# Expert 0 as one block of 144 columns, gathered by one-hot products

### Which function is being tuned?

```python
x = x + tanh(g_xattn) * attend(layernorm(x), ctx)      # gelu(h @ ctx.T) @ ctx, x: 8 x 112 x 256, ctx: 8 x 375 x 256
xf = layernorm(x).reshape(896, 256)
top1 = argmax(xf @ gate_w.T + gate_b)                   # one of 8 experts for each row
for e in range(8):                                      # w1: 1024 x 256, w2: 256 x 1024, float32
    y = relu(xf @ w1[e].T + b1[e]) @ w2[e].T + b2[e]
    out += where(top1 == e, y, 0)
x = x + tanh(g_ffn) * out
```

### What does the change do?

Expert 0 becomes one block of up to 144 rows: 128, and a spill of 16 that has its own small gather and scatter (for the residual rows). All eight batches take part in its one-hot gather. ScalarE centres the rows of each batch; the inverse deviation goes into the one-hot selection. The hidden layer and the output of this block are computed transposed, with 144 moving columns, and the output is turned back with four transposes. The counts and the table products stand in front of the block's first matrix, and the last two batches are routed together. The last batch's share of the logits goes from VectorE to ScalarE. Weights of expert 2 onwards no longer wait for the gather of block 2, and those of expert 7 wait for block 0's end, because their place is used for selections.

```diff
-C = E + 1
-BLOCKS = C
+C = E
+BLOCKS = E
+SPILL = 16
+WIDE = P + SPILL
...
             sp.wait_ge(first_in[1], 16)
-            sp.wait_ge(xg_in[0], 16)
             load_expert(2)
             sp.dma_start(b2b[:, D:E * D], b2[D:E * D].partition_broadcast(P)).then_inc(b2_in[1], 16)
-            for e in range(3, E):
+            for e in range(3, E - 1):
                 load_expert(e)
+            sp.wait_ge(y_done, 1)
+            load_expert(E - 1)
...
+            def centre(b):
+                act.wait_ge(stats2_ok, b + 1)
+                act.wait_ge(xnT_done, b + 1)
+                act.activation(xn2[0:S, b, :], x2[0:S, b, X0:RAW], ACT.Identity, scale=-1.0,
+                               bias=x2[0:S, b, MEAN:MEAN + 1]).then_inc(xn2_ok, 1)
...
-                    x_share(b)
-                if b == B - 2:
-                    expert_0()
+                if b == B - 2:
+                    pick_of_0(0, 1)
+                x_share(b)
                 if b >= 1:
-                    store_x2(b - 1)
-                if b == B - 1:
-                    first_halves()
+                    if b < B - 1:
+                        store_x2(b - 1)
+                    if b == B - 2:
+                        pick_of_0(1, 1)
+                        pick_of_0(2, 1)
+                    centre(b - 1)
+            store_x2(B - 2)
+            centre(B - 1)
             store_x2(B - 1)
+            pick_of_0(3, 2)
+            xgT0_copy()
+            relu_0()
...
-            add_last_logits()
-            route(6, 1, 5)
-            rank_one(5, 3)
-            route(7, 1, 6)
-            place(7)
-            rank_one(6, 4)
-            rank_one(7, 5)
-            pick(7, 5)
-            pick(6, 4)
+            own_count(3, 3, 2)
+            rank_of(3, 3, 2)
+            dve.wait_ge(rank_ok, 2)
+            dve.wait_ge(scale_0_ok, 4)
+            for b in (4, 5):
+                pick_of_0(b, rank[0:S, b:b + 1])
+            route(6, 2, 5)
+            dve.wait_ge(scale_0_ok, 5)
+            dve.wait_ge(rk_done, 3)
+            for b in (6, 7):
+                pick_of_0(b, ranks(6)[0:S, b * C:b * C + 1])
+            own_count(6, 2, 3)
+            rank_of(6, 2, 3)
+            dve.wait_ge(rank_ok, 3)
+            for b in (6, 7):
+                pick(b)
+            place(6, 2)
...
+            def gather_0(b):
+                pe.wait_ge(xn2_ok, b + 1)
+                for k in range(KD):
+                    mm = pe.matmul(x0_ps[k][:, 0:WIDE], xn2[0:S, b, k * P:(k + 1) * P], pick_x[0:S, b, :],
+                                   start=(b == 0), stop=(b == B - 1))
+                    if b == B - 1:
+                        mm.then_inc((half_done, xgT_done)[k], 1)
...
+                        mm = pe.matmul(hT_ps[part // 2][:, part % 2 * WIDE:(part % 2 + 1) * WIDE],
+                                       w1[:, 0, n * H + part * P:n * H + (part + 1) * P], xgT0[:, n, :],
+                                       start=(n == 0), stop=(n == KD - 1))
...
+                    mm = pe.matmul(yT_ps[:, k * WIDE:(k + 1) * WIDE], w2[:, 0, part * D + k * P:part * D + (k + 1) * P],
+                                   hid0[:, part, :], start=(part == 0), stop=(part == KH - 1))
...
+            def turn_y0():
+                pe.wait_ge(yT_ok, 1)
+                for k in range(KD):
+                    pe.transpose(ys_ps[:, k * P:(k + 1) * P], yT[:, k, 0:P], ident[:])
+                for k in range(KD):
+                    mm = pe.transpose(ys_ps[0:SPILL, D + k * P:D + (k + 1) * P], yT[:, k, P:WIDE], ident[:])
+                mm.then_inc(y_done, 1)
...
-            first_half(0).then_inc(half_done, 1)
-            first_half(1).then_inc(xgT_done, 1)
             pe.wait_ge(oh_ok, 4)
             pe.wait_ge(rank_read, 1)
-            rank_sums(5, 1)
-            up(0, (0, 1))
+            rank_sums(3, 3)
+            for b in range(EARLY):
+                pe.wait_ge(pick_x_ok, b + 1)
+                gather_0(b)
+            keep_warm(3)
+            for b in (4, 5):
+                pe.wait_ge(pick_end_ok, b - 3)
+                gather_0(b)
+            keep_warm(2)
...
+            pe.matmul(of_7, tri[0:S, :], oh[0:S, 7, :], start=False, stop=True).then_inc(rk_done, 1)
+            pe.wait_ge(pick_x_ok, 4)
+            gather_0(3)
+            keep_warm(1)
+            for b in (6, 7):
+                pe.wait_ge(pick_end_ok, b - 3)
+                gather_0(b)
+            pe.wait_ge(rank_read, 3)
+            pe.matmul(cnt_ps, ones[0:S, :], cum[0:S, 6, :], start=True, stop=False)
+            pe.matmul(cnt_ps, ones[0:S, :], oh[0:S, 6, :], start=False, stop=False)
+            pe.matmul(cnt_ps, ones[0:S, :], oh[0:S, 7, :], start=False, stop=True).then_inc(cnt_done, 1)
             pe.wait_ge(placed, 1)
...
+            for b in range(B):
                 tokens(b)
+            for b in range(B):
+                mm = spill_tokens(b)
             mm.then_inc(tok0_done, 1)
...
-            up(0, range(5, KH))
+            up_0(range(KH))
             pe.wait_ge(w2_in[0], 16)
-            down(0, 0, 0, range(0, KH - 2))
+            down_0(0, range(KH))
+            down_0(1, range(0, KH // 2))
             turn_block(1, 1)
-            down(0, 0, 0, range(KH - 2, KH))
+            down_0(1, range(KH // 2, KH))
+
             up(1, range(0, KH - 2))
+            turn_y0()
             turn_block(2, 0)
             up(1, range(KH - 2, KH))
...
-            for j in range(1, E - 1):
+            for j in range(1, BLOCKS - 2):
```

More of the change, by code:

```diff
@@ L131, in gated_cross_attention_moe @@
         rank = sb("rank", [P, B])
-        is_e0 = sb("is_e0", [P, EARLY])
+        scale_0 = sb("scale_0", [P, B])
+        spill_of = sb("spill_of", [P, B])
+        cnt = sb("cnt", [P, C])
+        cnt_add = sb("cnt_add", [P, C])
         cum = sb("cum", [P, B, C], BF16)
@@ L324, in _ @@
                 std_of_x(b)
+            of_x(2)
+            std_of_x(2)
             pool.memset(ones[:], 1.0).then_inc(pool_step, 1)
@@ L354, in _ @@
             pool.memset(cum[:, 0, :], 0.0).then_inc(consts_ok, 1)
-            for b in range(2, 6):
+            pool.memset(cnt_add[:], 0.0).then_inc(pool_step, 1)
+            pool.wait_ge(pool_step, 8)
+            pool.memset(cnt_add[:, 0:1], -float(SPILL)).then_inc(consts_ok, 1)
+            for b in range(3, 6):
                 of_x(b)
                 std_of_x(b)
-            for b in range(4):
+            for b in range(3):
                 of_x2(b)
@@ L365, in _ @@
                 running_count(b)
+            of_x2(3)
             of_x2(4)
+            pick(0, 1)
+            pick(1, 1)
             running_count(4)
-            pick(0, 1)
+            pick(2, 1)
             of_x2(5)
-            pick(1, 1)
-            pick(2, 1)
             running_count(5)
             running_count(6)
+            place()
             of_x2(6)
             of_x2(7)
[L376 to L380, removed]
+            for b in range(EARLY, 6):
+                pick(b, 2)
             def gather(to, idx):
@@ L393, in _ @@
             pool.wait_ge(rows0_ok, 1)
-            for j in (1, 2, 0, *range(3, BLOCKS)):
+            for j in (1, 2, 0):
+                landed = first_in[j] if j < 2 else xg_in[0]
+                gather(xg[:, j, :], from_row0[:, j:j + 1]).then_inc(landed, 16)
+            pool.wait_ge(spill_rows_ok, 1)
+            gather(xg[:, BLOCKS + 2, :], from_row0[:, C:C + 1]).then_inc(spill_in, 16)
+            for j in range(3, BLOCKS):
                 if j >= 4:
                     pool.wait_ge(xg_in[j % 2], 16 * (j // 2 - 1))
-                landed = first_in[j] if j < 2 else xg_in[j % 2]
-                gather(xg[:, j, :], from_row0[:, j:j + 1]).then_inc(landed, 16)
+                gather(xg[:, j, :], from_row0[:, j:j + 1]).then_inc(xg_in[j % 2], 16)
             pool.wait_ge(rows_ok, 1)
@@ L482, in store_x2, with pick_of_0, xgT0_copy, relu_0 @@
                 act.dma_start(x2_dram[b * S:(b + 1) * S, :], x2[0:S, b, 0:ROW]).then_inc(x2_stored, 16)
[L484 to L491, removed]
+            def centre(b):
[3 more added lines that the diff above has]
+                               bias=x2[0:S, b, MEAN:MEAN + 1]).then_inc(xn2_ok, 1)
+            def pick_of_0(b, group):
+                act.wait_ge(scale_0_ok, group)
+                act.wait_ge(picks0_ok, b + 1)
+                act.activation(pick_x[0:S, b, :], pick_r0[0:S, b, :], ACT.Copy,
+                               scale=scale_0[0:S, b:b + 1]).then_inc(pick_x_ok, 1)
+            def xgT0_copy():
                 act.wait_ge(half_done, 1)
-                act.activation(xgT[:, 0, 0:P], xg0_ps[0][:, 0:P], ACT.Copy).then_inc(half_ok, 1)
+                act.activation(xgT0[:, 0, :], x0_ps[0][:, 0:WIDE], ACT.Copy, scale=-1.0).then_inc(half_ok, 1)
                 act.wait_ge(xgT_done, 1)
-                act.activation(xgT[:, 0, P:2 * P], xg0_ps[1][:, 0:P], ACT.Copy).then_inc(xgT_ok, 1)
```

(118 more changed lines are left out.)

235 lines of the change are left out of this document (102 added, 133 removed).

### Where does the old version spend its time?

The page is one execution under the profiler, slowest core; times in us unless marked ns, Lnnn a source line. Parts: engine busy times, 40 slices in busy tenths (PEclk is TensorE's granted clock), DMA queues, the critical chain, the costliest instruction groups (busy, mean ns, idle before and its releaser), DMA issues.

```text
span 108.8 us, 2102 instructions
## 1 busy us (share of the span) xinstructions
PE 98.6 (91%) x676; PEld 90.4 (83%) x677; DVE 53.5 (49%) x206; ACT 31.9 (29%) x98; POOL 40.0 (37%) x97
## 2 busy tenths in 40 slices
PE   5997999998996995999999999999999999999800
PEld 5986888887876893999999899899998998998600
DVE  0362787598588783898623324153223250433010
ACT  5616355554351440332304123023041230220000
POOL 3268687335376647702403473030030120300330
PEclk9999999999999999999999999999999999999998
DMA  3999999999995103699999999999991010010100
GB/s 76 328 378 395 423 431 419 410 422 405 394 420 199 54 0 98 172 382 358 397 405 401 428 405 370 418 424 428 425 409 68 6 44 0 0 40 6 48 23 31
DMA packets 6799, 28.66 MB, mean 264 GB/s; under 512 B 1150, under 2 KB 2560, under 8 KB 4737
## 3 DMA queue, kind: packets, MB, share of 16 engines
q1 hardware_dynamic: 4752, 25.40, 58.2%
q0 software_dynamic: 864, 2.12, 6.4%
q10 hardware_dynamic: 1168, 0.98, 2.8%
HBM read 26.64 MB, written 2.11 MB: 264 GB/s over the span
## 4 chain that ended last, share of the span: by engine, by line
PE 66%; DVE 12%; DMA 7%; POOL 5%; issue 4%; SPq 1%; ACT 1%; POOLq 0%; DVEq 0%
PE bank L996 26%; PE bank L1005 26%; PE bank L946 6%; PE bank L935 4%; DMA x<-in_x 4%; DMA region<-x_rows,from_row 3%; DVE x L593 2%; PE bank L978 2%; DVE stats L609 2%; DVE cand L642 1%; DVE lg L632 1%; PE bank L925 1%; POOL mv L290 1%; POOL out_rows L388 1%; DVE first L647 1%
## 5 line engine op out<-in xcount | busy, mean ns | idle before, releaser
L996 PE MATMUL bank<-region,w 128*128 128x128 f32 x288 | 34.8, 277 | 0.9 <-ACT region L493 0.9
L996 PEld LDWEIGHTS bank<-region,w 128*128 128x128 f32 x288 | 33.8, 192 | 1.4 <-ACT region L493 0.9
L1005 PE MATMUL bank<-w,region 128*128 128x256 f32 x144 | 32.6, 380 | 0.0
L1005 PEld LDWEIGHTS bank<-w,region 128*128 128x128 f32 x144 | 26.7, 191 | 3.2
L529 ACT ACTIVATE region<-bank,smalls 128x128 f32<-128x128 f32 x40 | 12.5, 363 | 40.0 <-PE bank L996 40.0
L388 POOL DMA_INDIRECT out_rows<-region,to_row x9 | 8.9, 988 | 34.6 <-DVE region L838 33.2
L822 DVE TENSOR_SCALAR region<-bank,smalls 128x128 f32<-128x128 f32 x32 | 9.6, 346 | 13.6 <-PE bank L996 13.0
L383 POOL DMA_INDIRECT region<-x_rows,from_row x9 | 9.4, 1046 | 15.3 <-DMA region<-x_rows,from_row 12.0
L838 DVE SCALAR_TENSOR_TENSOR region<-bank,tg,region 128x256 f32<-128x256 f32 (+1 forms) x9 | 4.4, 484 | 20.9 <-PE bank L1005 20.9
L935 PEld LDWEIGHTS bank<-w,region 128*128 128x128 f32 x96 | 11.8, 192 | 1.0 <-DVE w L584 0.2
L946 PE MATMUL bank<-region,w 128*112 128x272 f32 x48 | 12.4, 394 | 0.0
(11 more groups left out here) (119 smaller groups left out, 81.7 us busy)
## 6 DMA issues: line engine op xcount, KB each, us to landing
w<-in_w1t SPq DMA_DIRECT2D x8, 1024.0 KB, 21.0
w<-in_w2t SPq DMA_DIRECT2D x8, 1024.0 KB, 23.0
region<-in_ctx SPq DMA_DIRECT2D x5, 792.0 KB, 11.7
region<-in_ctx SPq DMA_DIRECT2D x3, 408.0 KB, 7.2
region<-in_ctx SPq DMA_DIRECT2D x3, 384.0 KB, 4.4
x_rows<-x ACTq DMA_DIRECT2D x8, 113.8 KB, 6.5
b2b<-in_b SPq DMA_DIRECT2D x1, 896.0 KB, 12.0
x<-in_x_rest SPq DMA_DIRECT2D x1, 670.0 KB, 6.1
```

Of the source, the lines that this page charges most:

```text
L996: mm = pe.matmul(hT_ps[k][:, part % 2 * P:(part % 2 + 1) * P], w1[:, e, n * H + part * P:n * H + (part + 1) * P], xgT[:, j % 2, n * P:(n + ...
L1005: mm = pe.matmul(y[:, 0:D], hidT[:, q, part, :], w2[:, e, part * D:(part + 1) * D], start=(part == 0), stop=(part == KH - 1))
```

### How fast was the old version?

| | before |
|---|---|
| median of 3 runs | 110.78 us (109.94 to 110.88) |
| profiled execution | 110.59 us, span 108.8 us |
| TensorE products, busy | 98.6 us (91%) |
| VectorE, busy | 53.5 us (49%) |
| ScalarE, busy | 31.9 us (29%) |
| GpSimd, busy | 40.0 us (37%) |
| clock granted to TensorE | 0.995 of full speed on average |

### What did the forecast say?

The matrix engine was taken to bound the kernel wherever it has work, with VectorE's chain setting the routing tail. Sum: 110.8 - 5.0 (one block less) + 1.8 (later table) = 107.6 us, range 106.0 to 109.6.

### Faster or slower?

Run time went down by 3.6%.

| | before | after |
|---|---|---|
| median | 110.59 us (4 runs, 109.94 to 110.88) | 106.52 us (4 runs, 105.88 to 107.21) |
| profiled execution | 110.59 us, span 108.8 us | 105.88 us, span 104.1 us |
| TensorE products, busy | 98.6 us (91%) | 95.9 us (92%) |
| VectorE, busy | 53.5 us | 51.7 us |
| ScalarE, busy | 31.9 us | 35.5 us |

The changed kernel takes 0.9641 of the time before, with a 95% interval of 0.9549 to 0.9733. The profiled span is 4.7 us shorter.

A forecast was written before the change was run, and what follows sets the result against it.

The forecast's parts named there:

- The stretch behind the table: TensorE from the end of the table products to the last product: 65.0 us before, about 60.0 after, 5.0 saved.
- The end of the table products: Routing tail on VectorE's chain: selections, more table products and ScalarE's share make the table end 1.5 to 2 us later.
- The gathering products: In the routing tail on TensorE: they replace up products that stood there, and cost little more.
- the strongest way to a slower kernel: ScalarE copies and selections in series, block 2's gather behind weight loads: 6 us lost, 112.0 us; slower over 1%: 0.07.

### Why was the prediction right, and where a step of it was not?

The main cause is one block less behind the table products (the last step of the routing, which says which row stands in which block), with their end held in place. The changed kernel has seven blocks to do behind expert 0 instead of eight, and TensorE has no slack there: with one block's two matrices multiplied twice over, the last products came 7.25 us later and one run took 113.23 us. At the first matrix of block 3, a mark that both kernels have, one block less gives 7.24 us and 2.50 us are given back: 4.74 us, and the span fell by 4.7 us. The median went from 110.59 to 106.52 us.

The 2.50 us are a balance. More work behind the table costs 2.62 us for expert 0's first matrix (4.03 us, where 1.41 stood there before), about 0.3 for its second and 0.44 for turning its output back. The table ends 0.3 us later, and a new hole of 0.25 us stands in front of block 3. Against these goes the old hole of 1.18 us in front of the turn of block 1, which is closed; small differences make up the rest. So the closed hole is a part of the gain too, but only a part: closing it alone bought nothing, as the order below shows.

**The stretch behind the table.** The forecast took 65.0 us from the end of the table products to the last product before, and about 60.0 after. Measured, it was 59.9 us (38.44 to 98.35). The term is right, and so are the parts checked: 4.03 us for the first matrix of expert 0 (4.0 forecast), a turn of block 1 that waits for nothing, and 7.24 us a block (7.32 forecast).

**The end of the table products.** This is the term that was mis-sized: 1.5 to 2 us later were forecast, 0.3 us were measured (38.12 to 38.44). The chain from the last residual (the attention's result added to the last batch) to the table did grow as forecast, from 5.14 to 6.68 us. What the forecast left out is that the last residual itself came 1.22 us earlier. Executions differ here by some tenths of a microsecond: over all traces of kernels that share this part of the program with one or the other, the table ended 0.2 to 1.0 us later than before, still less than forecast. The change also routes the first three batches one batch sooner. With that alone undone the last residual came at 33.41 instead of 31.76 us, the table ended 1.65 us later and the kernel took 107.92 us. The trace of that run shows how: GpSimd's counts waited 3.6 us for the one-hot codes with the next batches' inverse deviations behind them in its queue, ScalarE waited 2.8 us for these, and TensorE 1.5 us for the copy that came after in ScalarE's queue. With 0.3 in place of 1.8 us the forecast's own sum gives 106.1 instead of 107.6 us; the median is 106.5.

**The gathering products.** The products that gather expert 0's rows were forecast to cost little. With 20 of the 32 left out the table ended 6.70 us behind the last residual, as against 6.68, so that holds. They do something that the forecast did not see: they keep TensorE at work. Without them TensorE stood idle for 0.49, 0.93, 0.64 and 0.63 us in the tail and was busy for 1.07 and then 0.72 us of two stretches of 2 us; its granted clock fell from 1.00 to 0.50 of full speed, which is 1.2 instead of 2.4 GHz, and expert 0's first matrix took 6.5 us instead of 4.2. That run, a single one, took 107.92 us. The Trainium skill, "TensorE: Matmul & The Clock Gate", Part 1, says that the gate lets through half or all of the clock by how busy TensorE has been of late; the trace agrees, with 0.50 behind the holes and 1.00 in the changed kernel.

**The order.** Neither part of the change is a gain by itself here. Putting the old block 0's first matrix behind the table, with nine blocks kept, gave 111.38 us against 110.26: the hole of 1.18 us was filled with work that had been free in front of the table. Putting the new block's first matrix in front of the table, with eight blocks, gave 111.07 us against 110.26, so the whole gain went, where only 2 us were expected to go. That expectation counted one hole, the landing of block 1's rows. It left out that the weight loads hang on the same chain: they are issued when block 1's rows have landed, so a table that ends 4.4 us later moves the weights by as much.

**What limits it now.** Block 3's first matrix needs the weights of expert 3, where the old block 3 needed those of expert 2, one expert sooner in the queue. It starts when they land: 58.66 us in the changed kernel, with the load landed at 58.60; 63.13 and 63.03 with the first matrix in front of the table; 59.50 and 59.39 with 128 columns. Counted from the first weight load that is 15.8, 15.7 and 16.4 us, whatever TensorE had done before. With 128 instead of 144 columns TensorE saved 0.36 us in the first matrix alone, and the time did not move: 106.51 us, with a hole of 1.40 us in front of block 3. With block 3's first matrix reading weights that had landed, that hole closed and the time was 105.46 us. So in the changed kernel TensorE and the weight stream are nearly tied: the timeline shows 0.25 us of idle time at that place (54.96 with 16 products that elsewhere take 3.45 us, then 58.66). A further block taken out would probably not be worth its whole length without sooner weights.

One line of the change bears on this and was not tested alone: the weight loads no longer wait for the rows of block 2, only for those of block 1. They were issued at 42.85 us, and VectorE took up block 2's rows at 44.23. An estimate from these rows is that with the old wait the loads, and with them block 3, would have come about 1.4 us later, so this line probably carries a part of the gain.

What the forecast named as the strongest way to a slower kernel, copies and selections in series and the gather of block 2 caught behind the weight loads, did not come: the eight copies of ScalarE took 4.0 us in all and yet the last residual came earlier, and the rows of block 1 lay ready 2 us before their turn. Those of block 2 were taken up at 44.23 us, 5 us before theirs at 49.65.

What stays open: two of the four runs of the changed kernel took 107.1 and 107.2 us with mean clocks of 0.986 and 0.983, the others 105.9. There is no trace of the longer ones. The mean clock does not order the runs by itself: with 128 columns the fastest run, 105.95 us, had the lowest mean clock of its four, 0.985. The landing of the weights is a candidate, as it moved by 0.6 us between two traces, but that is not shown. The other parts of the change that could have brought the last residual forward were not undone one by one.

### What carries over to other kernels?

Where TensorE has no hole, a block taken out is worth its whole length, but only if what hangs on the step in front of it stays in time: here the table releases the gather, the gather releases the weight loads, and these hold a block 20 us further on. When a product is moved across such a step, ask not only which hole it covers but what every engine's queue behind the step is waiting for. Work done while another engine is the limit may also be what holds TensorE's clock, so count its removal as a possible cost until a row shows the clock.

### What was unexpected of the hardware?

A saving of TensorE's time can vanish without a named wait. With 128 columns instead of 144 for expert 0, the hole of 1.40 us in front of block 3 is marked only as issue, yet it was a wait for weights: the load landed 0.1 us before the matrix started, and with weights that had landed long before, the hole closed. The 16 columns more are paid for, in spite of the weight loads that run beside the products: 4.03 / 32 = 126 ns a product at 144 columns against 3.67 / 32 = 115 ns at 128, a tenth more time for an eighth more columns.
